# Softmax attention: output product in two token tiles at the end of every slot instead of four at the end of two slots of four

**Trace summary.** The page is one execution under the profiler, slowest core; times in us unless marked ns, Lnnn a source line. Parts: engine busy times, 40 slices in busy tenths (PEclk is TensorE's granted clock), DMA queues, the critical chain, the costliest instruction groups (busy, mean ns, idle before and its releaser), DMA issues.

```text
span 2692.0 us, 41324 instructions
## 1 busy us (share of the span) xinstructions
PE 2664.1 (99%) x14090; PEld 2289.9 (85%) x14090; DVE 1751.5 (65%) x2672; ACT 1754.0 (65%) x2621; POOL 651.3 (24%) x399
## 2 busy tenths in 40 slices
PE   9999999999999999999999999999999999999999
PEld 6888888888888888888888888888888888888777
DVE  4555555555555555578777777777777777776665
ACT  2766666666666666658778787777777877775332
POOL 5233233322333333323011111101111111012331
PEclk9999999999999999999999999999999999999999
DMA  4111111111111111010000000000000000012221
GB/s 171 60 49 52 48 55 44 59 59 59 59 59 59 56 52 59 29 38 32 32 31 31 31 31 31 12 19 31 31 31 31 31 31 0 31 39 94 94 93 47
DMA packets 40069, 128.46 MB, mean 48 GB/s; under 512 B 5280, under 2 KB 5408, under 8 KB 39648
## 3 DMA queue, kind: packets, MB, share of 16 engines
q1 hardware_dynamic: 40032, 128.00, 13.9%
HBM read 125.88 MB, written 2.10 MB: 48 GB/s over the span
## 4 chain that ended last, share of the span: by engine, by line
PE 93%; DVE 5%; issue 1%; ACT 1%; DVEq 0%; DMA 0%; SPq 0%; ACTq 0%
PE pS L89 10%; PE pS L88 10%; PE pS L87 10%; PE pQK L87 9%; PE pQK L89 9%; PE pQK L88 9%; PE pG L87 5%; PE pG L88 5%; PE pG L89 5%; PE pV L87 4%; PE pS L1389 4%; PE pV L88 4%; PE pV L89 4%; PE pQK L1425 1%; DVE sq_lo L1281 1%
## 5 line engine op out<-in xcount | busy, mean ns | idle before, releaser
L87 PE MATMUL pQK<-xT_hi,w_hi 128*128 128x512 f32 x1024 | 406.9, 397 | 0.3 <-DVE xT_lo L151 0.3
L89 PE MATMUL pQK<-xT_hi,w_lo 128*128 128x512 f32 x1024 | 399.5, 390 | 0.0
L88 PE MATMUL pQK<-xT_lo,w_hi 128*128 128x512 f32 x1024 | 399.1, 390 | 0.0
L87 PE MATMUL pV<-wv_hi,xT_hi 128*128 128x256 f32 x1024 | 292.4, 286 | 0.0
L88 PE MATMUL pV<-wv_lo,xT_hi 128*128 128x256 f32 x1024 | 289.6, 283 | 0.0
L89 PE MATMUL pV<-wv_hi,xT_lo 128*128 128x256 f32 x1024 | 289.6, 283 | 0.0
L597 POOL TENSOR_TENSOR sq_acc<-sq_acc,sq 128x512 f32<-128x512 f32 x64 | 83.0, 1297 | 777.4 <-ACT sq L657 777.4
L1116 POOL TENSOR_TENSOR w_lo<-raw,w_hi 128x512 fp32r<-128x512 f32 x64 | 81.7, 1296 | 719.0 <-ACT w_hi L1146 719.0
L735 DVE TENSOR_TENSOR pr<-pS,decay 128x512 f32<-128x512 f32 (+1 forms) x128 | 74.0, 620 | 236.0 <-PE pS L89 226.9
L89 PEld LDWEIGHTS pQK<-xT_hi,w_lo 128*128 128x128 f32 x1024 | 192.5, 188 | 41.1
L88 PEld LDWEIGHTS pQK<-xT_lo,w_hi 128*128 128x128 f32 x1024 | 192.9, 188 | 37.1
(11 more groups left out here) (236 smaller groups left out, 7211.3 us busy)
## 6 DMA issues: line engine op xcount, KB each, us to landing
raw<-in_w SPq DMA_DIRECT2D x32, 768.0 KB, 4.3
raw_v<-in_v SPq DMA_DIRECT2D x32, 512.0 KB, 5.9
raw_o<-in_o SPq DMA_DIRECT2D x32, 512.0 KB, 3.4
raw<-in_w SPq DMA_DIRECT2D x32, 512.0 KB, 6.0
sw<-in_sum_w SPq DMA_DIRECT2D x32, 336.0 KB, 2.9
sm<-in_sum_m SPq DMA_DIRECT2D x32, 336.0 KB, 3.4
acc<-in_fw SPq DMA_DIRECT2D x7, 512.0 KB, 3.7
acc<-in_fm SPq DMA_DIRECT2D x7, 512.0 KB, 4.5
```

The lines of the kernel that those rows point to most:

```text
L87: nc.tensor.matmul(dst, a_hi, b_hi, start=first, stop=False)
L88: nc.tensor.matmul(dst, a_hi, b_lo, start=False, stop=False)
L89: return nc.tensor.matmul(dst, a_lo, b_hi, start=False, stop=last)
```

**Timings so far.**

- median time (lowest to highest): 2695.68 us (2695.21 to 2695.75)
- the profiled execution's own time: 2693.86 us
- its span: 2692.0 us
- TensorE matmul busy: 2664.1 us, 99%
- VectorE busy: 1751.5 us, 65%
- ScalarE busy: 1754.0 us, 65%
- GpSimd busy: 651.3 us, 24%
- granted TensorE clock: 0.999 of full
- PE share of the chain that ended last: 93%, VectorE 5%

**Task.**

```python
def _L1_attn_ref(hidden_states, Wq, bq, Wk, bk, Wv, bv, Wo, bo, gq, gk):
    BATCH, SEQ, D, HEADS, HD = 2, 512, 512, 32, 128
    q = (hidden_states @ Wq + bq).reshape(b, n, H, HD)
    k = (hidden_states @ Wk + bk).reshape(b, n, H, HD)
    v = (hidden_states @ Wv + bv).reshape(b, n, H, HD)
    q, k = rmsnorm(q, gq), rmsnorm(k, gk)
    attn = softmax(einsum('bhnd,bhmd->bhnm', q, k) * HD ** -0.5)
    out = einsum('bhnm,bmhd->bnhd', attn, v).reshape(b, n, H * HD)
    return out @ Wo + bo
```

**Patch.** Every slot now ends with two output tiles: slots 0 and 1 take tiles 0, 1 and 2, 3 of the first sequence, slots 2 and 3 those of the second. They always go to banks 2 and 3 of `pS`. `turn` no longer waits for the additions at tiles 0 and 1, and waits for them at tiles 2 and 3 in every slot. A `memset` of a spare column starts the semaphore `out_added` at 2, so that the wait values stay positive.

```diff
+HALF = ((0, 1), (2, 3))
+SHIFT = (2, 0)
+OUT_FREE = 2
@@ VectorE
-        def add_out(t, b):
-            for j in range(ST):
+        def add_out(t, b, tiles=range(ST), shift=0):
+            for j in tiles:
                 dve.wait_ge(out_done, 8 * (t - 1) + 4 * b + j + 1)
-                nc.vector.tensor_tensor(xres[:, b * ST + j, :], xres[:, b * ST + j, :], pS[:, j, :], ALU.add).then_inc(out_added, 1)
+                nc.vector.tensor_tensor(xres[:, b * ST + j, :], xres[:, b * ST + j, :], pS[:, j + shift, :], ALU.add).then_inc(out_added, 1)
...
-            if u in (1, 2) and live(4 * t - 4):
-                add_out(t, u - 1)
+            if live(4 * t - 4):
+                add_out(t, u // 2, HALF[u % 2], SHIFT[u % 2])
...
+            nc.vector.memset(eps[:, 1:2], 0.0).then_inc(out_added, OUT_FREE)
@@ TensorE
             for j in range(ST):
-                if added is not None:
-                    pe.wait_ge(out_added, added + j + 1)
+                if added is not None and j >= 2:
+                    pe.wait_ge(out_added, added + j - 1)
...
-        def output(t, b):
+        def output(t, b, tiles=range(ST), shift=0):
             pe.wait_ge(g_lo_done, 4 * t - 2 + 2 * b)
             pe.wait_ge(o_lo_done, t)
-            for j in range(ST):
+            for j in tiles:
                 ts = slice(j * P, (j + 1) * P)
-                mm3(nc, pS[:, j, :], ...)
-                mm3(nc, pS[:, j, :], ...).then_inc(out_done, 1)
+                mm3(nc, pS[:, j + shift, :], ...)
+                mm3(nc, pS[:, j + shift, :], ...).then_inc(out_done, 1)
...
-                turn(U - 2, 8 * (t - 1) + 4 * (u - 2) if u in (2, 3) and live(4 * t - 4) else None)
+                turn(U - 2, OUT_FREE + 8 * (t - 1) + 2 * u - 2 if live(4 * t - 4) else None)
...
-            if u in (1, 2) and live(4 * t - 4):
-                if live(U - 1):
-                    pe.wait_ge(exp_done, 4 * U)
-                elif u == 2:
-                    pe.wait_ge(out_added, 8 * (t - 1) + 4)
-                output(t, u - 1)
+            if live(4 * t - 4):
+                pe.wait_ge(exp_done, 4 * U)
+                output(t, u // 2, HALF[u % 2], SHIFT[u % 2])
@@ where TensorE leaves the stage
-                after.turn(UNITS - 2, None)
+                after.turn(UNITS - 2, OUT_FREE + 8 * (PAIRS - 1) - 2)
```

More of the change, by code:

```diff
@@ L1015, in softmax_attention @@
     gqk = sbuf("gqk", [P, 2])
-    eps = sbuf("eps", [P, 1])
+    eps = sbuf("eps", [P, 2])
     ones_r = sbuf("ones_r", [P, P], f32r)
@@ L1180, in inverse_norms @@
             ge(act, qkn_done, 2 * U)
-            nc.scalar.activation(rst[:], pQK[:], ACT.Ln, bias=eps[:], scale=1.0 / HD).then_inc(lg_done, 1)
+            nc.scalar.activation(rst[:], pQK[:], ACT.Ln, bias=eps[:, 0:1], scale=1.0 / HD).then_inc(lg_done, 1)
             act.wait_ge(lg_done, U + 1)
@@ L1336, in constants @@
             dve.wait_ge(tab_loaded, 32)
-            nc.vector.memset(eps[:], QK_EPS).then_inc(const_ready, 1)
+            nc.vector.memset(eps[:, 0:1], QK_EPS).then_inc(const_ready, 1)
+            nc.vector.memset(eps[:, 1:2], 0.0).then_inc(out_added, OUT_FREE)
             nc.vector.tensor_copy(ones_r[:], ones[:]).then_inc(const_ready, 1)
@@ L1400, in values @@
             ins.then_inc(pv_done, 1)
-        def output(t, b):
+        def output(t, b, tiles=range(ST), shift=0):
             pe.wait_ge(g_lo_done, 4 * t - 2 + 2 * b)
             pe.wait_ge(o_lo_done, t)
-            for j in range(ST):
+            for j in tiles:
                 ts = slice(j * P, (j + 1) * P)
-                mm3(nc, pS[:, j, :], g_hi[:, 2 * b, ts], g_lo[:, 2 * b, ts], o_hi[:, 0, :], o_lo[:, 0, :], True, False)
-                mm3(nc, pS[:, j, :], g_hi[:, 2 * b + 1, ts], g_lo[:, 2 * b + 1, ts], o_hi[:, 1, :], o_lo[:, 1, :], False, True).then_inc(out_done, 1)
+                mm3(nc, pS[:, j + shift, :], g_hi[:, 2 * b, ts], g_lo[:, 2 * b, ts], o_hi[:, 0, :], o_lo[:, 0, :], True, False)
+                mm3(nc, pS[:, j + shift, :], g_hi[:, 2 * b + 1, ts], g_lo[:, 2 * b + 1, ts], o_hi[:, 1, :], o_lo[:, 1, :], False, True).then_inc(out_done, 1)
         def project_qk(U, t, p, b):
@@ L2101, in _ @@
                 ffn.up(0, 2, bank[0], 2)
-                pe.wait_ge(soft.out_added, 8 * (PAIRS - 1) + 4)
+                pe.wait_ge(soft.out_added, OUT_FREE + 8 * (PAIRS - 1) + 4)
                 after.output(PAIRS, 1)
@@ L2106, in _ @@
                 ffn.up(0, 3, bank[1], 0)
-                pe.wait_ge(soft.out_added, 8 * PAIRS)
+                pe.wait_ge(soft.out_added, OUT_FREE + 8 * PAIRS)
                 ffn.run()
```

**Outcome.** New time over old: 1.0047, so close to no change.

The changed kernel takes 2706.57 us (median of six runs, 2704.69 to 2708.12) against 2694.12 us for the kernel before (six runs, 2692.30 to 2695.75): a ratio of 1.0047, 95% interval 1.0037 to 1.0057. It is 12.4 us slower, and the profiled execution's span is 2705.4 us against 2692.0.

What follows compares the result with a forecast made beforehand. The prediction took TensorE to bound the softmax stage, so only waits could move: 24 us added in the turns less 7 us back from sq_lo, 17 us slower. It forecast 2712 us, between 2702 and 2722.

Steps and rivals of the forecast that it cites:

- TensorE is bound, no matmul added, only waits move: Softmax stage: TensorE works 16.48 us a slot without a gap; a pair of heads keeps 65.92 us slots, 10.9 us products.
- the turn's third and fourth tile wait 0.4 us: Head of every slot: transposes of tiles 2 and 3 wait for VectorE's additions; sixty slots at 0.4 us make 24 us.
- 7 us come back from sq_lo: Slot from 1730.83 to 1747.96: its 0.65 us wait for sq_lo shrinks, about 0.5 us a pair, 7 us in 15 pairs.
- The way named to the other side: VectorE reaches the additions 0.5 us sooner, the turn never stops, sq_lo wait gone: 2688 us; chance of faster 0.09.

**Why the direction was right and the size too large.**

**Main cause of the outcome.** The kernel became slower because TensorE stops in the turn, the sixteen transposes of probabilities at the head of every slot, for VectorE's additions of the output product just ahead. These additions stand behind v_lo, the low part of the values, in VectorE's order and end some 1.5 us after the turn has begun. A turn took 1.91 us before and takes 2.19 or 2.29 us after, in 60 slots, about 20 us. Started ahead of v_lo, 0.6 us sooner, the additions leave every steady turn at 1.91 us, and the kernel takes 2685.4 us instead of 2706.6. Started 1.2 us later, they make it 2779.0 us. This is shown from both sides. About half of the 20 us is given back elsewhere, by a wait for sq_lo (the low part of the squares of q and k) that goes away.

**The step "TensorE is bound, no matmul added, only waits move"** held. A pair of heads, four slots, was put at 65.92 us of slots and 10.9 us of products, 76.8 us. Without either wait it takes 76.73 us, in the changed kernel with the additions ahead of v_lo as in the kernel before with GpSimd's o_lo (the low part of the output weights) kept apart from sq_lo. With the turn's stops it takes 78.12 us, and with the wait for sq_lo 77.42.

**The step "the turn's third and fourth tile wait 0.4 us"** had the mechanism right and the size too large: measured are 0.28 us in half of the slots and 0.38 in the other half, 20 us and not 24. Two of its terms were each some 0.06 us too long. Counted from the end of the norms ahead of the turn, 5.45 us before it, the second addition was put at an end of 7.0 us; in the slot with the turn at 1735.21 the two additions, from 1735.42, end at 1736.70, which is 6.94 us. The start behind a release was taken as about 0.1 us. The projection matmuls behind the last four transposes start at 1737.16; transposes are 0.104 us apart, so by this estimate these four began at about 1736.74, 0.04 us behind the release. In the kernel before, sq_lo ended at 1744.14 us and the norms that waited for it started at 1744.20, 0.06 us behind. Where 0.38 us were measured, the additions start 0.30 us behind the turn instead of 0.21, and the third tile stops as well as the fourth.

**The step "7 us come back from sq_lo"** was right in kind and too small. In slot 0, the first of a pair, GpSimd's o_lo ran beside sq_lo in the kernel before, and sq_lo took 2.13 us instead of 1.21. The product at the end of every slot makes ScalarE's and GpSimd's weight splits start 2.2 us earlier against slot 0, so o_lo is just over when sq_lo starts. It was forecast as a part of the wait, 0.5 us a pair (over 15 pairs 7.5 us and not 7), and the whole of it went: 0.69 us a pair, 10 us. With o_lo kept apart from sq_lo and nothing else changed, the kernel before drops by 10.0 us to 2683.4.

**A term that the forecast lacked** adds 3.6 us. In the last pair, GpSimd's first subtraction of feed-forward weights runs beside qkn (the scaled q and k) at the end of the first slot, and the two qkn stretch from 1.41 to 3.42 us. In the kernel before, this subtraction started only when qkn was over (2371.30 against 2369.74 us), and that slot had no output product, so no addition there that the next turn waited for. Now TensorE waits for the additions behind qkn, stops for 1.92 us and then runs seven matmuls at half clock. With the subtraction held back until VectorE is through with that slot, TensorE's slot falls from 23.09 to 19.49 us and the kernel from 2706.6 to 2703.9.

**The sum.** 20 us of stops, less 10 us of sq_lo, and 3.6 us of the last pair make 13.6 us; the two spans differ by 13.4 and the medians by 12.4. The forecast of 24 less 7, 17 us, was above that because the two errors of sizing pushed the same way, and the missing term happened to take back part of them, which was luck. The forecast time of 2712 us in place of 2706.6 also started from 2695.68 us, the median of three runs, where six runs of the kernel before give 2694.12. The way named to the other side, additions 0.5 us sooner and a time of 2688 us, is what putting them ahead of v_lo did: 2685.4 us, although the second slot of the last pair still stopped for 1.44 us.

**What to carry to other kernels.**

Spreading work evenly takes away the cover that a large block gave: before, four tiles of product ahead of the turn left VectorE time to finish the first ones. When a product is cut in two, find the consumer's place in the other engine's program order first; here putting the two additions ahead of v_lo is worth 21 us. And a short wait on a VectorE operation that sometimes takes nearly twice its time is a sign to look at GpSimd in the same microseconds: one added wait there, which kept o_lo apart from sq_lo, was worth 10 us in the kernel before, with the product left where it was.

**What the runs showed of the hardware.**

In these traces VectorE and GpSimd held each other up for whole instructions when VectorE's had both inputs in SBUF. In the kernel before, sq_lo (1.21 us alone) started at 1742.01 during GpSimd's first half of o_lo. It took 2.13 us, and GpSimd's two halves took 3.52 us instead of 2.55: these sizes are those of each waiting once for the other. A qkn that started 0.18 us behind GpSimd's subtraction of 2.40 us in the changed kernel took 2.76 us instead of 0.74:

```profile
2377.87 2.76 DVE L1292 SCALAR_TENSOR_TENSOR qkn<-qk,gqk,rst 128x512 f32<-128x512 f32 x1 [2.72 <-ACT rst L1188]
```

That is the subtraction's rest of 2.22 us with its own time, less 0.2 us. g_lo, which reads one of its two tensors from PSUM, kept its 0.74 us beside o_lo. The Trainium skill, SBUF — State Buffer, section "SBUF: two separate sides", calls the port pair of the two "an exclusive lock, not a bandwidth split" for a VectorE operation with two inputs in SBUF against a GpSimd operation that reads SBUF; by that rule these sizes are to be expected, and the trace agrees.

The granted clock was not foretold by the length of a stop. After a stop of 1.92 us in the turn it was 0.51 for about 3 us (1.2 GHz), which cost 7 matmuls 0.2 us each. With the additions started 1.2 us later still, a stop of 3.23 us at the same place was followed by matmuls at 1.00, and with stops of 1.1 or 1.2 us in every slot it was 1.00 from 1700 to 1800 us. What made the difference is open.
